# Query rows of a graph attention layer: loaded once to 64 partitions, one-hots turned and multiplied tile by tile

## The diff under test

The window of query rows is loaded once per group, to 64 partitions. Each tile's one-hot is turned by itself, four transposes of [128, 64] instead of two of [128, 128], and its copy to SBUF is [64, 512] instead of [128, 256]. Four query products of 96 columns over 64 rows stand in the place of two of 192 columns over 128 rows. The zeros beside the windows, and the fill that made them, are gone.

```diff
--- before.py
+++ after.py
@@ -158,7 +158,7 @@
         ahead = sb("ahead", [P, NG])
         ex = sb("ex", [P, 2, G, 2 * D])
         onehot = sb("onehot", [P, RO, G, P])
-        onehot_t = sb("onehot_t", [P, 2, 2, P])
+        onehot_t = sb("onehot_t", [WIN, 2, G, P])
         ea = sb("ea", [D + 1, RE, G, P])
         late = sb("late", [P, RE * 2 * D + 2 * G * D + 2 * G * W1 + 2 * CT * D])
         score = sb("score", [P, 2, G, HEADS])
@@ -191,7 +191,7 @@
         ends = [0]
         for size in (RE * 2 * D, 2 * G * D, 2 * G * W1, 2 * CT * D):
             ends.append(ends[-1] + size)
-        qw = late[:, ends[0]:ends[1]].rearrange("p (a b) -> p a b", b=2 * D)
+        qw = late[0:WIN, 0:RE * D].rearrange("p (a b) -> p a b", b=D)
         prod = late[:, ends[1]:ends[2]].rearrange("p (a b c) -> p a b c", b=G, c=D)
         vals = late[:, ends[2]:ends[3]].rearrange("p (a b c) -> p a b c", b=G, c=W1)
         outs = late[:, ends[3]:ends[4]].rearrange("p (a b c) -> p a b c", b=CT, c=D)
@@ -244,7 +244,7 @@
         ps_misc = banks[:, 7, :]
         ps_e = [banks[:, b, 0:G * D] for b in range(2)]
         ps_q = [banks[:, 2 + b, 0:G * D] for b in range(2)]
-        ps_t = banks[:, 4, 0:2 * P]
+        ps_t = banks[0:WIN, 4, :]
         ps_sum1 = [banks[0:W1, 5 + b, 0:WIN] for b in range(2)]
         ps_iota = [banks[:, 5 + b, WIN:2 * WIN] for b in range(2)]
         ps_exp = [banks[:, 5 + b, 2 * WIN:2 * WIN + G * HEADS].rearrange("p (a b) -> p a b", b=HEADS)
@@ -471,9 +471,7 @@
                     r = g % RE
                     if g >= RE:
                         sp.wait_ge(s_qe, g - RE + 1)
-                    for half in range(2):
-                        sp.dma_start(qw[half * WIN:(half + 1) * WIN, r, half * D:(half + 1) * D],
-                                     query[bass.ds(node, WIN), :]).then_inc(s_qw[r], 16)
+                    sp.dma_start(qw[:, r, :], query[bass.ds(node, WIN), :]).then_inc(s_qw[r], 16)
 
                 for g in range(RE):
                     load_edges(g)
@@ -726,10 +724,10 @@
                 def query_rows(g):
                     b, r = g % 2, g % RE
                     pe.wait_ge(s_oht, g + 1)
-                    pe.wait_ge(s_qw[r], 32 * (g // RE + 1))
-                    for j in range(2):
-                        last = nc.tensor.matmul(ps_q[b][:, 2 * j * D:2 * (j + 1) * D], onehot_t[:, b, j, :],
-                                                qw[:, r, :], start=True, stop=True)
+                    pe.wait_ge(s_qw[r], 16 * (g // RE + 1))
+                    for u in range(tiles_of_group(g)):
+                        last = nc.tensor.matmul(ps_q[b][:, u * D:(u + 1) * D], onehot_t[:, b, u, :], qw[:, r, :],
+                                                start=True, stop=True)
                     last.then_inc(s_qe, 1)
 
                 def turn_onehot(g):
@@ -737,10 +735,8 @@
                         pe.wait_ge(s_oh1, g + 1)
                     if g == 1:
                         pe.wait_ge(s_oht, g)
-                    for j in range(2):
-                        last = nc.tensor.transpose(
-                            ps_t[:, j * P:(j + 1) * P],
-                            onehot1[:, g % RO, 2 * j:2 * j + 2, :].rearrange("p a b -> p (a b)"), ident[:, :])
+                    for u in range(G):
+                        last = nc.tensor.transpose(ps_t[:, u * P:(u + 1) * P], onehot1[:, g % RO, u, :], ident[:, :])
                     last.then_inc(s_tr1, 1)
 
                 def sum_values(g):
@@ -1316,7 +1312,6 @@
                         weigh_rows(g)
                     if g == PLAIN + 1:
                         scale_weights()
-                        V.memset(qw, 0.0)
                     if g > PLAIN:
                         if (g - 1) % 2 == 0:
                             ats = slot_values(g - 1)
```

## The computation

```python
def _L1_gnn_ref(x, edge_index, edge_attr, ...):
    Q_h = (x @ Wq + bq).reshape(N, H, D)
    K_h = (x @ Wk + bk).reshape(N, H, D)
    V_h = (x @ Wv + bv).reshape(N, H, D)
    E = (edge_attr @ We + be).reshape(-1, H, D)
    src = K_h[src_idx]
    dest = Q_h[dst_idx]
    score = src * dest / jnp.sqrt(D)
    score = score * E
    score = jnp.exp(jnp.clip(score.sum(-1, keepdims=True), -5.0, 5.0))
    msg = V_h[src_idx] * score
    wV = jax.ops.segment_sum(msg, dst_idx, num_segments=N)
    Z = jax.ops.segment_sum(score, dst_idx, num_segments=N)
    h_out = wV / (Z + 1e-06)
```

## Baseline

| | before |
|---|---|
| time, median of 3 runs | 4118.96 us (4116.66 to 4119.75) |
| the profiled execution's own time | 4117.75 us |
| its span | 4116.0 us |
| granted TensorE clock, mean | 0.688 of full speed |
| GpSimd busy | 3084.8 us (75%) |
| TensorE matmuls busy | 2794.0 us (68%) |
| VectorE busy | 2364.3 us (57%) |
| ScalarE busy | 886.4 us (22%) |
| chain that ended last, by line | L561 31% and L553 26% (the gathers of the two layers) |

### Profiler output for the unedited kernel

One profiled execution on the slowest core, in us unless ns is written; L12 is line 12 of the kernel. 1 busy time (PEld: TensorE's weight loads), 2 busy tenths in 40 slices (PEclk: granted clock), 3 DMA queues, 4 the chain that ended last, 5 costly groups with the idle time before them and its releaser, 6 DMA issues.

```text
span 4116.0 us, 43641 instructions
## 1 busy us (share of the span) xinstructions
PE 2794.0 (68%) x13014; PEld 2470.0 (60%) x13014; DVE 2364.3 (57%) x5683; ACT 886.4 (22%) x1978; POOL 3084.8 (75%) x3254
## 2 busy tenths in 40 slices
PE   4556555555555565555678788788887887777877
PEld 3445444444444454444577777777787776776776
DVE  8855445444544544454556666666666666666656
ACT  1223222222232223222211111111111111111111
POOL 6777777777777777777677777777777777777776
PEclk7666766776676567666676766766667667777666
DMA  4122222222222222222355555555555554555554
GB/s 117 40 53 51 51 46 45 46 51 46 45 46 51 45 46 51 46 45 46 77 133 133 137 134 133 134 134 137 133 134 133 137 135 132 133 134 136 133 135 112
DMA packets 288338, 381.32 MB, mean 93 GB/s; under 512 B 153198, under 2 KB 195839, under 8 KB 288095
## 3 DMA queue, kind: packets, MB, share of 16 engines
q0 software_dynamic: 130400, 248.07, 25.5%
q1 hardware_dynamic: 157695, 130.40, 11.0%
HBM read 358.46 MB, written 19.72 MB: 92 GB/s over the span
## 4 chain that ended last, share of the span: by engine, by line
POOL 56%; issue 19%; PE 8%; DMA 7%; DVE 7%; ACT 1%; SPq 1%; DVEq 0%; POOLq 0%; ACTq 0%
POOL rows L561 31%; POOL rows L553 26%; DMA rows<-key_value,src_i 6%; PE banks L750 3%; PE banks L722 2%; PE banks L731 2%; DVE late L1342 1%; DVE late L1336 1%; DVE late L1350 1%; DVE score L1365 1%; DMA rows<-in_x,src_c 1%; PE banks L741 1%; PE banks L666 1%; DVE onehot L990 1%; ACT banks L889 0%
## 5 line engine op out<-in xcount | busy, mean ns | idle before, releaser
L553 POOL DMA_INDIRECT rows<-key_value,src_i x1661 | 1572.0, 946 | 524.6 <-issue 454.8
L561 POOL DMA_INDIRECT rows<-in_x,src_c x1408 | 1342.1, 953 | 429.1 <-issue 422.1
L666 PE MATMUL banks<-ex,onehot 128*128 128x192 f32 x3168 | 981.5, 479 | 830.5 <-DVE ex L1098 830.3
L666 PEld LDWEIGHTS banks<-ex,onehot 128*128 128x128 f32 x3168 | 811.4, 283 | 990.9 <-DVE ex L1098 986.2
L750 PE MATMUL banks<-onehot,late 128*104 128x64 f32 x3322 | 553.6, 332 | 410.5 <-DVE late L1342 407.0
L750 PEld LDWEIGHTS banks<-onehot,late 128*104 128x104 f32 x3322 | 502.6, 239 | 542.4 <-DVE late L1342 537.3
L1098 DVE SCALAR_TENSOR_TENSOR ex<-banks,ex 128x384 f32<-128x384 f32 x396 | 219.5, 554 | 892.5 <-ACT ex L842 891.6
L722 PE MATMUL banks<-we_sb,ea 97*128 97x96 f32 x3322 | 621.3, 351 | 0.0
L722 PEld LDWEIGHTS banks<-we_sb,ea 97*128 97x128 f32 x3322 | 603.7, 271 | 0.0
L1336 DVE TENSOR_TENSOR late<-rows,banks 128x384 f32<-128x384 f32 x416 | 230.1, 553 | 637.0 <-DMA rows<-key_value,src_i 626.6
L731 PE MATMUL banks<-late,onehot_t 128*128 128x192 f32 x1664 | 519.5, 454 | 2.0 <-DMA late<-query 2.0
(11 more groups left out here) (180 smaller groups left out, 1771.2 us busy)
## 6 DMA issues: line engine op xcount, KB each, us to landing
ea<-in_edge_t SPq DMA_DIRECT2D x415, 192.0 KB
rows<-key_value,src_i POOLq DMA_INDIRECT x1661
rows<-in_x,src_c POOLq DMA_INDIRECT x1408, 2.5
late<-query SPq DMA_DIRECT2D x832, 24.0 KB
key_value<-qkv SPq DMA_DIRECT2D x24, 400.0 KB, 3.0
x<-in_x SPq DMA_DIRECT2D x7, 672.0 KB, 7.7
query<-qkv SPq DMA_DIRECT2D x24, 192.0 KB, 3.4
out<-late SPq DMA_DIRECT2D x24, 192.0 KB
```

The lines of the kernel that those rows point to most:

```text
L553: pool.indirect_dma_start(out=to[0:n, r, u, :], out_offset=None, in_=table, in_offset=bass.IndirectOffsetOnAxis(ap=src_i[0:n, g * G + u:g ...
L561: pool.indirect_dma_start(out=xr[:, g % R0, u, :], out_offset=None, in_=x, in_offset=bass.IndirectOffsetOnAxis(ap=src_c[:, t:t + 1], axis= ...
L666: last = nc.tensor.matmul(ps_sum0[b], onehot[:, r, u, :], ex[:, b, u, :], start=u == 0, stop=u == G - 1)
```

## A guess before measuring

GpSimd's gathers were taken to bound the second layer, 416 x 5.0 = 2080 us either way, with TensorE's additions hidden under that pace. Net no change, perhaps 1 us more at the tail: 4120 us, range 4112 to 4142 us.

## Measured

Slower: a run takes 11.1% more time than it did.

| | before | after |
|---|---|---|
| time, median of 8 runs each | 4119.36 us | 4578.87 us (4572.53 to 4581.03) |
| ratio to before | | 1.1114, 95% interval 1.1102 to 1.1126 |
| the profiled execution's own span | 4116.0 us | 4578.1 us |
| granted TensorE clock, mean of the span | 0.688 | 0.583 |

The change makes the kernel 460 us slower. The page after shows where in the span this lies: the engines' busy tenths and the granted clock in 40 slices.

What follows compares the result with a forecast made beforehand.

Steps and rivals of the forecast that it cites:

- strongest way to slower: Second layer: denser TensorE throttled, 5.5 us pace for 139 groups, 70 us, ending near 4189 us; slower by over 0.2%: chance 0.20.
- The second layer runs at the pace of the gathers: Second layer: four GpSimd gathers make 5.0 us a group, 2080 us for 416 groups, before and after the change.
- The new query products have the shape of the edge products: TensorE's query products, each group: about 1.52 us like the edge products, 0.25 us more than the old 1.27.
- The transposes add at most 0.54 us: TensorE's transposes, each group: twice as many with the same 128 moving columns cost at most another 0.54 us.
- With 0.8 us more at a clock of 0.66 TensorE stays just under 5.0 us: TensorE, second layer: 4.16 us busy a group plus 0.8 comes to about 4.95, under the gathers' 5.0.
- The 5.5 us that was estimated for the low clock: TensorE at 1.2 GHz, second layer: a group grows from 4.8 to about 5.5 us, over the gathers' pace.
- At a clock of 0.84 a group has over 1.5 us to spare: TensorE, second layer: at a granted clock of 0.84 a group stays over 1.5 us below the gathers' pace.
- The ring of six groups: Second layer's six-group ring of rows: should carry low-clock stretches of tens of us, so GpSimd seldom stands still.
- ScalarE's larger copy, the halved loads and the missing fill: Copy at most 0.37 us more, hidden behind edge products; SyncE one load instead of two; first layer loses a fill.

## Review

### Why the prediction was wrong

The prediction was no change, 4120 us, in a range up to 4142, and 4189 for its strongest way to slower; the kernel took 4579 us. The main cause of the 460 us is that the four query products go over 64 rows. They hold TensorE's clock at 1.2 GHz for the whole second layer and cut short the overlap of its weight loads with its matmuls, so that TensorE, at 6.11 us a group of four tiles, and no longer GpSimd's gathers, at 5.0 us, sets the pace. With nothing else of the change touched, and rows of zeros added to make them 128 rows, the kernel takes 4146.9 us: 432 of the 460 us are gone. The 432 us have two parts:

- **The clock, 238 us.** With 65 rows the kernel takes 4384.5 us, with 128 rows 4146.9 us. Both spend the same 5.54 to 5.55 us on a group at 1.2 GHz, but with 65 rows the granted clock stays at 0.50 for the whole second layer, and with 128 it comes to 0.65 to 0.72. With 65 rows a group's TensorE work is over the gathers' 5.0 us all the time, with 128 only in stretches.
- **The turns between products over many rows and over 64, 194 us.** At each, the weight loads stand idle for 0.17 us and start 0.07 us before the matmul ahead ends, where others start some 0.4 us before. Going from 64 to 65 rows took the group at the low clock from 6.03 to 5.55 us and the kernel from 4578.9 to 4384.5 us. 416 groups times 0.48 us are 200 us.

The rest, 4146.9 - 4118.2 = 29 us, stays with the narrower products and the doubled transposes. It is a net and no sum of two prices: with the products alone narrowed, over 128 rows, the kernel took 4204.1 us, 86 us more than before.

Point by point:

- *The second layer runs at the pace of the gathers, 5.0 us a group, which the change does not touch.* Right for the kernel before, and the gather's own 945 ns did not change. After the change TensorE sets the pace, 6.11 us a group on average.
- *The new query products have the shape of the edge products and cost as much, 0.25 us more than the old ones.* Mis-sized: it was 0.62 us more. They equal them in columns, not in rows (64 against 97). At the low clock they took 1.95 us from start to start against 1.66 for the edge products before, and made the edge products and value sums next to them 0.13 and 0.12 us longer. With 65 rows they take 1.70.
- *The transposes add at most 0.54 us.* Right: +0.42 us at the low clock. Alone they cost nothing: two more of them in the kernel before gave 4118.5 us, at a granted clock of 0.73 to 0.78 in the second layer.
- *With 0.8 us more at a clock of 0.66 TensorE stays just under 5.0 us.* This is the step that failed. The clock was taken as given from the trace of before, but it depends on the work. It fell to 0.50 and stayed, and at that clock a group takes 6.03 us. The 5.5 us that was estimated for the low clock is what it takes with 128 rows (5.54); the other 0.48 us is the turns, which the sum did not have.
- *At a clock of 0.84 a group has over 1.5 us to spare.* That is the kernel before: 13.32 / 89 x 22 = 3.3 us a group leaves 1.7. With the 0.8 us added it is an estimated 0.9. It did not matter, as the clock never came up.
- *The ring of six groups carries the low stretches of tens of us.* With 128 rows, where the clock rises again, it nearly does: 317 gathers in 400 us against 320 before. After the change the stretch lasted from the start of the second layer to the end, about 2500 us, and no ring carries that.
- *The strongest way to slower: the clock falls, for a third of the groups, 70 us.* The direction was named, but its cause was not (it was put to TensorE being denser), and its extent was too small: all 416 groups, each 1.1 us over the gathers' pace.
- *ScalarE's larger copy, the halved loads and the missing fill do not matter.* Nothing in the profile after speaks against it: the copy took 578 ns and waited for TensorE.

The page "TensorE: Matmul & The Clock Gate" of the Trainium skill says in Part 1 that the throttled clock is the default and that activity of TensorE releases it. This case agrees only in part: before, and with 128 rows, the clock rose in mid-work, but after the change TensorE was busy for 397 of every 400 us and the clock never rose. The measurement decides: here busy time did not bring the clock up.

In this case a weight load of 128 columns at the low clock takes 0.325 us over 64 rows and 0.333 over 65 or 97, and a group takes 5.55 us with query products over 65 rows and 5.54 over 128. The same page of the Trainium skill says in Part 2 that a weight load takes as long over 32 rows as over 128. The trace agrees within 0.01 us for the rows that it has. It is the clock that the rows change, and at 64 the turns.

What stays open: with the products alone changed, over 128 rows and with the two-tile transposes kept, the kernel took 4204.1 us and the clock stayed at 0.50, though a group at the low clock was shorter (5.12 us) than with 128 rows and four transposes (5.54) or with two transposes added to the kernel before (5.16), where it rose. So the mix of instructions matters beside the rows, and transposes seem to help the clock. No run isolates why, nor why more rows help.

### What to carry to other kernels

Here four products over 65 rows cost as much of TensorE's time at 1.2 GHz as over all 128 (1.70 us), and they cost the clock too. Where TensorE is near the pace of another engine, compare its work at 1.2 GHz with that pace, not its busy share at the mean clock. Before, this was 4.74 against 5.0 us: a margin of 0.26 us, where the change added 1.29 us at that clock. Rows of zeros can be cheaper than fewer rows (4146.9 against 4578.9 us), and a change that trims wasted rows of the array should be priced as if the clock could stay at its lower level.

### What the runs showed of the hardware

- TensorE, busy for 396 to 397 of every 400 us, stayed at 1.2 GHz for the whole second layer (some 2500 and 2300 us) when the query products went over 64 or 65 rows, and rose to 2.4 GHz in between when they went over 128, half of which were zeros: 4384.5 us with 65 rows against 4146.9 with 128, and nothing but the rows changed.
- It also stayed at 1.2 GHz with four products of 96 columns over 128 rows in the place of two of 192 and two transposes a group: 5.12 us a group, 4204.1 us.
- With one of four products over 64 rows and three over 128 the clock lay at 0.62 to 0.67 by stretch, 4278.0 us.
- From products over 97 rows to products over 64 and from 64 to 128 the next weight load starts 0.07 us before the matmul ahead ends, in place of 0.36 with 128 rows: 0.17 us idle each, and with both turns a group is 0.48 us longer at the low clock. From 97 to 65 there is no such gap.
- With two more transposes a group the clock from 2500 to 3300 us was 0.75, where it was 0.67 to 0.69, and they cost no time; over the whole span it was higher than before in nine executions of ten.
